# Dense chunks added up one at a time, over four banks, halves of banks and whole banks; degrees brought to tiles by TensorE

### What does this kernel compute?

```python
def _gcn_conv(h, row, col, ew, dis, W, b):
    xw = h @ W
    norm = dis[row] * ew * dis[col]
    msg = norm[:, None] * xw[row]
    agg = segment_sum(msg, col, num_segments=N)
    return agg + (dis * dis)[:, None] * xw + b

ew = clip(abs(edge_weight), 1e-6, None)
deg = segment_sum(ew, dst, N) + 1.0
dis = rsqrt(deg)
h = layernorm(x)
for W, b, g, be in ((W1, b1, g1, be1), (W2, b2, g2, be2)):   # two graph layers
    h_res = h
    h = relu(layernorm(_gcn_conv(h, src, dst, ew, dis, W, b)) * g + be) + h_res
x = x + h
# then, on layernorm(x): 8 experts of three 256 x 256 layers each, with batch norm
# and relu, summed with softmax gates; the sum is added to x
```

### What does the change do?

Every dense chunk gets a sum and an add of its own (168 instead of 96), in the single chunk's window (75 to 300 columns). Chunks 0 to 83 rotate over four banks, those of `psY` and `psH`; chunks 84 to 139 lie by twos in halves of the two banks of `psY`; chunks 140 to 167 alternate between these two banks. The places for wide one-hots go from 7 to 12. In the prologue VectorE's statistics of x come in one row, two casts of the sources go from VectorE to ScalarE, the second square root moves forward, the mask `tsel` with its product and its reduction are gone, and TensorE transposes `deg1` and multiplies it with a 56 x 25 selection `to_tile`. ScalarE's second half of clearing `dense_A` moves ahead of the degrees, and VectorE's batch-norm parameters and tile masks move behind the table.

```diff
-PARTS = [(0, 2), (2, 2), (4, 2), (6, 1)]
-NPART = len(PARTS)
 ...
-WIDTH = [[width(g * ROW + (4 + 2 * a) * 128, (256, 128)[a]) for g in range(DG)] for a in range(2)]
-WIDTH_MAX = max(max(w) for w in WIDTH)
+WIDTH = [width(g * ROW + (C - 1) * 128, 128) for g in range(DG)]
+WIDTH_MAX = max(WIDTH)
 TILE_GROUPS = [ceil((mean + SIGMAS * dev) / ROW) for mean, dev in (edges_below(T * (t + 1)) for t in range(DT))]
-ND = C
+ND = 12
 ...
+FOUR_BANKS = TILE_GROUPS[0] * C
+BY_TWO = C * sum(NT * w <= 256 for w in WIDTH)
+assert WIDTH == sorted(WIDTH)
+
+
+def dense_place(n):
+
+    if n < FOUR_BANKS:
+        return n // 2 % 2, n % 2, 0
+    if n < BY_TWO:
+        return 0, n % C // 2 % 2, 256 * (n % C % 2)
+    return 0, n % 2, 0
+
+
+def takes_next_to(i, c):
+
+    def ended(by):
+        at = i * C + c + by
+        return dense_chunks(*divmod(at, C)).stop if at >= 0 else 0
+
+    def taken(by):
+        near, far = ended(by - 1), ended(by - 3)
+        if near <= FOUR_BANKS - 4:
+            return far
+        return near - (FOUR_BANKS <= near < BY_TWO and near % C in (1, 3, 5))
+    return range(taken(-1), taken(0))
 ...
+    slab = NT * WIDTH_MAX
+    one_hot_d = [early_w["lo1"][:, n * slab:(n + 1) * slab] for n in range(ND)]
+    iota_d = early_w["lo1"][:, ND * slab:(ND + 1) * slab]
+    base_i = early_w["lo1"][:, (ND + 1) * slab:(ND + 1) * slab + DCH].bitcast(I32)
 ...
-                if XP[p][0] == first_half:
-                    x_root(1, first_half, NT)
                 x_norm(p)
             if 0 <= p - 1 < len(XP):
                 x_columns(p - 1)
             if p >= 2:
                 x_rows(p - 2)
+            if p == 1:
+                act.wait_ge(s_src_in, 32)
+                a.activation(lsrc[:, ROW:2 * ROW], lsrc[:, 0:ROW].bitcast(I32), ACT.Copy).then_inc(s_early_act, 1)
+            if p == 2:
+                x_root(1, first_half, NT)
+            if p == 8:
+                act.wait_ge(s_cols, 3)
+                a.activation(in_groups(srcs), by_column(psY[:, 0, :]), ACT.Copy).then_inc(s_srcs, 1)
 ...
+        act.wait_ge(s_cols, 4)
+        act.wait_ge(s_A_clear, 5)
+        clear(half, NT * DN, half // 5)
+        act.sem_inc(s_early, 1)
 ...
-        act.wait_ge(s_cols, 4)
-        act.wait_ge(s_A_clear, 5)
-        clear(half, NT * DN, half // 5)
-        act.sem_inc(s_early, 1)
 ...
-            last = q.matmul(psY[:, 1, 320:320 + G], shift16[:, 112 - 16 * j:240 - 16 * j], deg1[:, :, j],
-                            start=j == 0, stop=j == 7)
+            last = q.transpose(psY[0:G, 1, 16 * j:16 * j + 16], deg1[:, :, j], ident[0:16, 0:16])
+        last.then_inc(s_cols, 1)
+        pe.wait_ge(s_deg_split, 1)
+        for h in range(2):
+            last = q.matmul(psY[:, 1, 320:320 + NT], deg_of[:, h, :], to_tile[:, h, :], start=h == 0, stop=h == 1)
         last.then_inc(s_deg, 1)
         pe.wait_ge(s_par_in, 16 * 10)
 ...
-            k = part_of(c)
-            p = g * NPART + k
-            first, count = PARTS[k]
             if n == 0:
                 pe.wait_ge(s_dis, 1)
-            if c == first and p >= 2:
-                pe.wait_ge(s_dense_take, p - 1)
+            if n == 0:
+                pe.wait_ge(s_t1_raw, len(XP))
+            if n >= BY_TWO or n >= FOUR_BANKS and n % C == 0:
+                pe.wait_ge(s_dense_take, n - 1)
+            elif n >= FOUR_BANKS:
+                if n % C % 2 == 0:
+                    pe.wait_ge(s_dense_take, n - 2)
+            elif n >= 4:
+                pe.wait_ge(s_dense_take, n - 3)
             pe.wait_ge(s_dense_d, n + 1)
             pe.wait_ge(s_dense_s, n + 1)
-            w = NT * part_width(g, k)
-            q.matmul(psY[:, p % 2, 0:w], one_hot_s[n % NS], one_hot_d[n % ND][:, 0:w], start=c == first,
-                     stop=c == first + count - 1).then_inc(s_dense_used, 1)
+            w = NT * WIDTH[n // C]
+            buffer, bank, at = dense_place(n)
+            q.matmul((psY, psH)[buffer][:, bank, at:at + w], one_hot_s[n % NS], one_hot_d[n % ND][:, 0:w], start=True,
+                     stop=True).then_inc(s_dense_used, 1)
 ...
 
         for b in range(4):
             x_stats(b)
+        dve.sem_inc(s_var_x, 1)
         x_rstd(0, 0, sum(n for _, n in XB[:4]))
+        for b in range(4, len(XB)):
+            x_stats(b)
+        dve.sem_inc(s_var_x, 1)
         destinations()
+        x_rstd(1, sum(n for _, n in XB[:4]), NT)
         weights()
         degree_onehots(0)
-        sources()
-        for b in range(4, len(XB)):
-            x_stats(b)
-        x_rstd(1, sum(n for _, n in XB[:4]), NT)
         degree_onehots(1)
-        tiles_and_sources()
+        tiles()
+        spans()
         degree_onehots(2)
-        spans()
         degree_onehots(3)
 ...
+        dve.wait_ge(s_cols, 5)
+        for n, op in enumerate((ALU.is_ge, ALU.is_lt)):
+            last = v.scalar_tensor_tensor(deg_of[:, n, :], iota[0:G, :], first_node[:, 0:1], psY[0:G, 1, 0:T], op, ALU.mult)
+        last.then_inc(s_deg_split, 1)
 ...
-        pre(v.tensor_tensor(tsel[:, :, :], tsel[:, :, :],
-                            psY[:, 1, 320:320 + G].unsqueeze(1).broadcast_to([128, NT, G]), ALU.mult))
-        pre(v.tensor_reduce(deg[:, :], tsel[:, :, :], AX.X, ALU.add))
-        pre(v.scalar_tensor_tensor(deg[:, :], deg[:, :], flag[:, 1:2], degf[:, :], ALU.mult, ALU.add))
+        pre(v.scalar_tensor_tensor(deg[:, :], psY[:, 1, 320:320 + NT], flag[:, 1:2], degf[:, :], ALU.mult, ALU.add))
 ...
-                    v.tensor_tensor(part, part, psY[:, p % 2, 0:NT * w].rearrange("p (j d) -> p j d", d=w),
-                                    ALU.add).then_inc(s_dense_take, 1)
-                if n % C == C - 1:
+            for n in takes_next_to(i, c):
+                g, k = n // C, n % C
+                w = WIDTH[g]
+                shared = FOUR_BANKS <= n < BY_TWO and k in (0, 2, 4)
+                buffer, bank, at = dense_place(n)
+                if k == 0:
+                    regs = [dve.alloc_register(f"base{g}_{m}") for m in range(C)]
+                    dve.load(regs, base_i[0:1, g * C:(g + 1) * C])
+                    bases[:] = [(reg, dve.snap(reg, min_val=0, max_val=DN - w)) for reg in regs]
+                dve.wait_ge(s_dense_used, n + 1 + shared)
+                if n == 0:
+                    dve.wait_ge(s_A_clear, A_CLEARS)
+                else:
+                    dve.wait_ge(s_dense_take, n)
+                part = dense_A[:, :, ds(bases[k][1], w)]
+                sums = (psY, psH)[buffer][:, bank, at:at + NT * w]
+                v.tensor_tensor(part, part, sums.rearrange("p (j d) -> p j d", d=w),
+                                ALU.add).then_inc(s_dense_take, 1)
```

More of the change, by code:

```diff
@@ L283, in build_inside @@
     t2st = pre_sb("t2st", [128, BT, D])
-    gext = pre_sb("gext", [G, 2 * NPART + 2])
-    diag = pre_sb("diag", [G, 2 * G + 2 * NPART * DG])
+    gext = pre_sb("gext", [G, 2 * C + 2])
+    diag = pre_sb("diag", [G, 2 * G + 2 * C * DG])
     dint = pre_sb("dint", [128, CH], I32)
-    rest = pre_sb("rest", [128, DG, 2 * NPART])
-    shift16 = pre_sb("shift16", [16, 240])
+    rest = pre_sb("rest", [128, DG, 8])
     gnum = pre_sb("gnum", [128, 6, G])
@@ L292, in build_inside @@
     low = pre_sb("low", [128, G])
-    parts = pre_sb("parts", [128, 2, DG, NPART])
-    widths = pre_sb("widths", [128, 2, DG, NPART])
+    parts = pre_sb("parts", [128, 2, DG, C])
+    widths = pre_sb("widths", [128, 2, DG, C])
     flag = pre_sb("flag", [128, 4])
     deg1 = pre_sb("deg1", [16, G, 8])
-    tsel = pre_sb("tsel", [128, NT, G])
+    first_node = pre_sb("first_node", [G, 2])
+    first_int = pre_sb("first_int", [G, 2], I32)
+    to_tile = pre_sb("to_tile", [G, 2, NT])
+    deg_of = pre_sb("deg_of", [G, 2, T])
     deg = pre_sb("deg", [128, NT])
@@ L339, in build_inside @@
     mid.close()
-    one_hot_d = [early_w["lo1"][:, n * 500:n * 500 + 500] for n in range(ND)]
-    iota_d = early_w["lo1"][:, ND * 500:ND * 500 + 500]
-    base_i = early_w["lo1"][:, 4000:4000 + DG * NPART].bitcast(I32)
+    slab = NT * WIDTH_MAX
+    one_hot_d = [early_w["lo1"][:, n * slab:(n + 1) * slab] for n in range(ND)]
+    iota_d = early_w["lo1"][:, ND * slab:(ND + 1) * slab]
+    base_i = early_w["lo1"][:, (ND + 1) * slab:(ND + 1) * slab + DCH].bitcast(I32)
     t1_copy = [early_w[("lo2", "hi1")[j // 16]][:, (j % 16) * D:(j % 16 + 1) * D] for j in range(NT)]
@@ L378, in build_inside @@
     s_hn, s_xT, s_xT_sb, s_t1, s_t1_raw = (sem(n) for n in ("s_hn", "s_xT", "s_xT_sb", "s_t1", "s_t1_raw"))
-    s_oh_b, s_ohw, s_deg1, s_deg1_sb, s_deg = (sem(n) for n in ("s_oh_b", "s_ohw", "s_deg1", "s_deg1_sb", "s_deg"))
+    s_ohw, s_deg1, s_deg1_sb, s_deg_split, s_deg = (sem(n) for n in ("s_ohw", "s_deg1", "s_deg1_sb", "s_deg_split", "s_deg"))
     s_degv, s_sqrt_deg, s_dis = sem("s_degv"), sem("s_sqrt_deg"), sem("s_dis")
@@ L454, in build_inside @@
     A_CLEARS = 5 + ceil((NT * DN - NT * D) / (NT * D // 5))
```

(131 more changed lines are left out.)

25 lines of the change are left out of this document (3 added, 22 removed).

### Where does the old version spend its time?

One profiled execution on the slowest core, in us unless ns is written; L12 is line 12 of the kernel. 1 busy time (PEld: TensorE's weight loads), 2 busy tenths in 40 slices (PEclk: granted clock), 3 DMA queues, 4 the chain that ended last, 5 costly groups with the idle time before them and its releaser, 6 DMA issues.

```text
span 1075.2 us, 16063 instructions
## 1 busy us (share of the span) xinstructions
PE 931.5 (87%) x5193; PEld 795.1 (74%) x5193; DVE 784.5 (73%) x2069; ACT 608.4 (57%) x1057; POOL 536.1 (50%) x567
## 2 busy tenths in 40 slices
PE   1960777799999899829979999999999999999987
PEld 1850656677777788728868887888888888778886
DVE  6887688866866786576786788778778867856754
ACT  3736888888982121134654555565554457466765
POOL 7502777777656777256734654366457743000000
PEclk9965999999999999959999999999999999999999
DMA  5307734443335474332313222222323331010000
GB/s 179 103 15 253 232 102 128 119 137 115 112 94 184 150 235 123 107 114 81 103 40 118 85 68 81 89 73 76 118 72 91 110 108 53 11 40 1 2 20 10
DMA packets 65424, 106.15 MB, mean 99 GB/s; under 512 B 10111, under 2 KB 49494, under 8 KB 65342
## 3 DMA queue, kind: packets, MB, share of 16 engines
q0 software_dynamic: 23520, 64.26, 20.5%
q1 hardware_dynamic: 41822, 40.87, 11.8%
HBM read 88.78 MB, written 16.31 MB: 98 GB/s over the span
## 4 chain that ended last, share of the span: by engine, by line
PE 50%; DVE 26%; ACT 11%; issue 7%; DMA 3%; POOL 2%; DVEq 1%; SPq 0%; ACTq 0%; POOLq 0%
PE psH L1167 14%; PE psE L1040 12%; PE psY L1167 6%; ACT hid L877 6%; PE psY L1060 6%; PE psH L1070 3%; PE psY L1078 3%; DVE onehot L1556 3%; DVE hid_lo L1834 2%; ACT hid_hi L880 2%; DMA ring<-table,srcs 2%; POOL ring L670 2%; DVE acc L1912 2%; PE psN L1121 2%; DVE stats L1628 1%
## 5 line engine op out<-in xcount | busy, mean ns | idle before, releaser
L670 POOL DMA_INDIRECT ring<-table,srcs x490 | 499.8, 1020 | 347.4 <-PE psE L1040 178.3
L1040 PE MATMUL psE<-ring,onehot 128*128 128x256 f32 x980 | 265.7, 387 | 44.6 <-DMA ring<-table,srcs 38.1
L877 ACT ACTIVATE hid<-psH,hid_b,hid_s 128x512 f32<-128x512 f32 (+2 forms) x224 | 162.8, 727 | 175.6 <-PE psH L1167 154.9
L1834 DVE TENSOR_TENSOR hid_lo<-hid,hid_hi 128x512 fp32r<-128x512 f32 (+2 forms) x224 | 140.1, 633 | 146.1 <-ACT hid_hi L880 145.8
L1040 PEld LDWEIGHTS psE<-ring,onehot 128*128 128x128 f32 x980 | 183.2, 192 | 77.7 <-issue 37.4
L1556 DVE TENSOR_SCALAR onehot<-iota,dm,ew 128x128 f32<-128x128 f32 x490 | 148.8, 354 | 1.7 <-issue 0.5
L880 ACT ACTIVATE hid_hi<-hid 128x512 fp32r<-128x512 f32 (+2 forms) x224 | 131.3, 586 | 7.1
L1167 PE MATMUL psY<-w_hi,hid_hi 128*128 128x256 f32 x400 | 119.6, 299 | 17.0 <-DVE hid_lo L1834 17.0
L1060 PE MATMUL psY<-early_lo,early_hi 128*128 128x100 f32 (+17 forms) x336 | 107.1, 408 | 18.6 <-DVE dense_A L1586 18.5
L1167 PE MATMUL psY<-w_lo,hid_hi 128*128 128x256 f32 x400 | 113.0, 282 | 0.0
L1167 PE MATMUL psY<-w_hi,hid_lo 128*128 128x256 f32 x400 | 112.9, 282 | 0.0
(11 more groups left out here) (266 smaller groups left out, 1487.0 us busy)
## 6 DMA issues: line engine op xcount, KB each, us to landing
ring<-table,srcs POOLq DMA_INDIRECT x490, 2.8
early_lo<-in_L_ffn_W SPq DMA_DIRECT2D x16, 256.0 KB, 8.8
hn<-in_x SPq DMA_DIRECT2D x6, 512.0 KB, 7.6
normed<-hn SPq DMA_DIRECT2D x6, 512.0 KB, 2.9
table<-agg SPq DMA_DIRECT2D x6, 512.0 KB, 5.3
h_res<-resid SPq DMA_DIRECT2D x5, 512.0 KB, 5.1
h_res<-normed SPq DMA_DIRECT2D x4, 512.0 KB, 5.3
early_lo<-table SPq DMA_DIRECT2D x1, 2048.0 KB, 9.4
```

The source lines that it names most:

```text
L670: p.indirect_dma_start(ring[:, m % RING, :], None, table[layer], bass.IndirectOffsetOnAxis(ap=srcs[:, col:col + 1], axis=0)).then_inc(s_ga ...
L877: a.activation(hid[:, m, 0:w], psH[:, m, 0:w], ACT.Relu, bias=hid_b[:, l, col:col + 1], scale=hid_s[:, l, col:col + 1]).then_inc(s_hid_fre ...
L1040: q.matmul(psE[:, m % 2, 0:D], onehot[:, mc % RING, :], ring[:, mc % RING, :], start=c == 0, stop=c == C - 1).then_inc(s_used, 1)
L1834: v.tensor_tensor(hid_lo[l][:, m, 0:w], hid[:, m, 0:w], hid_hi[l][:, m, 0:w].bitcast(F32), ALU.subtract).then_inc(s_hid_lo, 1)
```

### How fast was the old version?

| | |
|---|---|
| median of three executions | 1080.1 us |
| profiled execution: its own time, its span | 1077.12 us, 1075.2 us |
| TensorE matmuls, busy | 931.5 us (87%) |
| VectorE, busy | 784.5 us (73%) |
| ScalarE, busy | 608.4 us (57%) |
| GpSimd, busy | 536.1 us (50%) |
| start of the first gather | 98.54 us |
| first and last add into `dense_A` (96 of them, median 416 ns) | 108.4 and 339.0 us |
| VectorE waiting for ScalarE's second square root of the x variances | 3.14 us, until 41.61 us |

### What did the forecast say?

The prediction took the prologue's VectorE chain (41 to 84 us) and TensorE in the first layer (230 to 372 us) to bound the kernel. Prologue 9 plus dense sums 15 made 24 us: 1056 us, range 1043 to 1068 us.

### Did it help?

About level: a run takes 0.25% less time than it did.

The changed kernel takes 1077.16 us (median of 20 executions, 1074.25 to 1079.95) against 1080.19 us for the kernel before in the same series (20 executions). The ratio is 0.9975, with a 95% interval from 0.9964 to 0.9985. The kernel is faster by 3.0 us; 24 us were forecast.

What follows compares the result with a forecast made beforehand.

Steps and rivals of the forecast that it cites:

- The prologue: 9 us earlier gathers: Prologue chain through VectorE, 41 to 84 us: mask, its product and reduction go, so the gathers start 9 us earlier.
- Narrower dense matmuls: 9 us on TensorE: First layer where TensorE bounds: dense matmuls fall from 586 to 423 ns over roughly 100 chunks, saving 9 us.
- Four banks: 8 us of waits recovered: First layer before 230 us: four banks recover perhaps 8 us of matmuls' waits for VectorE's add to free a bank.
- 72 more adds, 12 us, with 2 us given back: First layer: 72 more adds, some 12 us on VectorE with room, and two alternating banks at the end cost 2 us.
- Net 15 us from the dense sums: First layer: narrower matmuls and four banks, less the cost of more adds and alternating banks, gain 15 us net.
- The strongest way to the other side: Last 84 chunks: TensorE waits for VectorE, some 0.4 us each; with lost clock 34 us back, 1090 us; slower 0.05.

### Why was the prediction wrong?

The forecast was 1056 us, a gain of 24 us: 9 us from the prologue, 9 us from narrower matmuls, 8 us from four banks, and 2 us lost to more adds. The kernel took 1077.2 us, a gain of 3.0 us. **The main cause is a cost that the forecast left out: for each of 24 groups VectorE now loads seven window positions into registers, mostly in 1.62 us instead of 0.34 us for four, and the instructions behind the load, the adds that free TensorE's banks among them, wait until it is done. With one load instead of 24, and all 168 adds kept with their address arithmetic, the kernel took 1066.0 us, 11.2 us less.**

That is about half of the 21 us that are missing. The other half lies where the forecast had four banks (in use up to about 205 us) win back 8 us of waits before 230 us. It can be read from when VectorE adds the sums of the gathered groups into `agg`, us from the span's start, in one profiled execution of each kernel ("new prologue alone" has the dense sums of the kernel before, "one load" is the changed kernel with one load in place of 24):

| add of | before | new prologue alone | new sums, one load | changed kernel |
|---|---|---|---|---|
| 10th group | 196.9 | 186.8 | 187.0 | 190.1 |
| 13th group | 230.3 | 220.2 | 224.1 | 230.5 |
| 23rd group | 344.9 | 334.9 | 330.4 | 343.2 |

With the old sums the prologue's 10 us of lead stay as they are. The new sums without the 23 loads win nothing up to 187 us, lose 3.9 us by 224 us, and win 8.3 us from there to 330 us, where TensorE bounds. The 23 loads then take 12.8 us, in all three stretches.

Point by point:

- **The prologue: 9 us earlier gathers. Right.** The first gather starts at 90.49 instead of 98.54 us, 8.05 us earlier. The changed prologue with the old dense sums took 1070.4 us, 9.5 us under the 1079.8 us of the kernel before in that series, so the lead also reaches the end when nothing takes it away.
- **Narrower dense matmuls: 9 us on TensorE. The size held; the loads took it away.** From 98 to 400 us the records of dense matmuls fell from 107.1 to 91.4 us, though some of them ran at half clock (the granted clock was 0.50 from 205 to 210 us). In the changed kernel TensorE's busy time from 230 to 372 us went from 138.2 to 129.0 us with no earlier end of the stage: it waited instead. With one load in place of 24 the stretch from 224 to 330 us did gain 8.3 us on the old sums; no run has the narrower matmuls by themselves.
- **Four banks: 8 us of waits recovered. Wrong, and not for the loads alone.** TensorE's matmuls waited 18.5 us for dense adds before and 38.3 us after (98 to 340 us), and still 24.9 us with a single load and 22.0 us with no register work. Group sums of the first layer were mostly 6 to 8 us ahead of the kernel before up to 197 us, and level with it at 230 us. There VectorE works on the normalization of finished tiles (single operations of up to 1.3 us, and fours of 1.4 to 1.7 us), and loads and adds stand in the same queue. That this work is what keeps the four banks from paying fits the traces, but no run takes it away.
- **72 more adds, 12 us, with 2 us given back. Mis-sized, and incomplete.** The adds grew by 16.9 us (40.4 to 57.3 us). The loads grew by 28 us (8.5 to 36.8 us), on the same queue, and had no term at all, although the diff shows four registers becoming seven. The forecast took VectorE's idle time for room; in the profile a register load isn't counted as busy, and the engine stood idle behind it, for 0.88 us behind one load near 200 us.
- **Net 15 us from the dense sums. Wrong in sign.** With the same prologue, old sums took 1070.4 us and new ones 1077.2 us: a loss of 6.8 us. With all register work taken out of both, they took 1070.35 and 1064.5 us: a gain of 5.9 us. So even without the loads the term was less than half of what I had put. What holds the rest stays open: besides the waits for VectorE that remain (22.0 us), TensorE's granted clock from 98 to 340 us was lower with the new sums (0.90) than with the old ones (0.96), both without register work, and no run separates the two.
- **The strongest way to the other side** named TensorE waiting on VectorE for the last 84 chunks. The direction was right, but the larger part of VectorE's lateness wasn't the number of adds: with all 168 adds at their shapes and no register loads but one, the kernel was 11.2 us faster.

The same kind of load was free in the arrangement of the kernel before. Loading seven registers instead of four there (1.03 us instead of 0.34 us each) gave 1080.0 us, no difference, and removing the register work from the old sums with the new prologue gave no difference either (1070.35 against 1070.38 us). There VectorE spent 45.2 us waiting for TensorE ahead of its adds, and the first add of a group came a chunk after its load. The length of a load alone isn't the difference: with the seven positions of the changed kernel loaded as four and three, 0.34 + 0.75 = 1.10 us a group, it took 1074.4 us, 8.4 us more than with a single load. That VectorE's room is what hid the loads in the old arrangement fits the traces; no run gives the new one such room. Moving the new loads behind the previous group's last add didn't help (1080.0 us): the trace shows VectorE idle for 1.09 us behind such a load there too.

A lower clock isn't what took the 11.2 us. TensorE's granted clock from 98 to 340 us was 0.96 before and 0.89 after, and fell to 0.72 from 200 to 230 us, after its matmuls had been busy for 18.6 of 25 us. But the kernel with a single load had 0.90 from 98 to 340 us and was 11.2 us faster. From 200 to 230 us it had 0.87, so a part of the loads' price may have come by way of the clock.

The Trainium skill, "Runtime: NRT & Kernel Launch", section "Instruction fetch mechanics", puts a register load at about 200 ns per register. Most seven-register loads agree (1623 / 7 = 232 ns); six of them (1034 / 7 = 148 ns) and the four-register loads (342 / 4 = 86 ns) don't, and the measurement decides. By that figure three registers more would have been 0.6 us a group, an estimate of 14 us for 24 groups, where the traces show 28 us.

### What carries over to other kernels?

When a change adds addresses that are only known at run time, count the register loads on the queue of the engine that reads them, as a term of its own: in this profile they don't appear in its busy time. Ask where in that queue the load stands and who waits for the instruction behind it; the same kind of load was free in one arrangement and cost half a microsecond each in the other (11.2 us for 23). And split a change with two independent parts in the sum and on the chip: here a gain of 9.5 us and a loss of 6.8 us looked like one gain of 3.

### What was unexpected of the hardware?

The time of a register load doesn't grow evenly with the number of registers, and it depends on where the row starts. Four registers from a row that starts at a multiple of four words took 342 to 344 ns, and three took 751 ns. Seven took two times within one kernel: the changed kernel packs its rows by sevens, so only the rows of groups 0, 4, 8, 12, 16 and 20 start at a multiple of four words (the positions themselves begin at one, word 3900 of their buffer). Five of these six loads took 1034 to 1043 ns and the very first 1120 ns; the other eighteen took 1620 ns or more. Groups 16, 17, 20 and 21 (duration three times, in ns, then the start in us):

```profile
L1585 DVEq TENSOR_LOAD <-early_lo x1: 1040/1040/1040, 254.1 to 254.1; - x1
L1585 DVEq TENSOR_LOAD <-early_lo x1: 1624/1624/1624, 260.5 to 260.5; - x1
...
L1585 DVEq TENSOR_LOAD <-early_lo x1: 1034/1034/1034, 295.8 to 295.8; - x1
...
L1585 DVEq TENSOR_LOAD <-early_lo x1: 1625/1625/1625, 304.5 to 304.5; - x1
```

The kernel before with seven registers loaded bears it out: of its 24 rows only the last starts off a multiple of four (word 89), and its load took 1630 ns where the median is 1034 ns. Size, engine and kernel are the same within each of the two, so the start of the row makes the difference of 0.6 us.

This would fit four words being fetched at once where the load starts at a multiple of four words, and any others one at a time: 342 + 3 x 231 = 1035 and 7 x 232 = 1624 (worked out from these durations; the 751 ns for three registers are more than 3 x 231 = 693). A row of eight words with two loads of four would by that take an estimated 0.69 us instead of 1.62 us; it wasn't tried.
